# Graph edge stage: the low-part subtraction of VectorE between the big product and the one-hots of odd steps

**Trace summary.** The page is one execution under the profiler, slowest core; times in us unless marked ns, Lnnn a source line. Parts: engine busy times, 40 slices in busy tenths (PEclk is TensorE's granted clock), DMA queues, the critical chain, the costliest instruction groups (busy, mean ns, idle before and its releaser), DMA issues. The chain is left out here.

```text
span 2353.4 us, 58960 instructions
## 1 busy us (share of the span) xinstructions
PE 2086.7 (89%) x13709; PEld 1664.4 (71%) x13710; DVE 1816.8 (77%) x5089; ACT 1521.1 (65%) x3457; POOL 1287.0 (55%) x1272
## 2 busy tenths in 40 slices
PE   2786799999999999999999998785399999999998
PEld 1675466666666666666666665674399999999998
DVE  7566799999999999999999998676256656656654
ACT  0344688888888888888888886465254444554454
POOL 0454566666666666666666665266524524524422
PEclk6898899999999999999999999886699999999999
DMA  4554787878878777887888876654323233233222
GB/s 132 106 161 118 203 238 228 243 233 238 235 236 236 236 237 234 236 234 236 235 237 235 238 231 177 198 174 141 120 47 76 62 58 75 60 61 75 38 44 45
DMA packets 282771, 391.30 MB, mean 166 GB/s; under 512 B 74487, under 2 KB 212231, under 8 KB 282593
## 3 DMA queue, kind: packets, MB, share of 16 engines
q0 software_dynamic: 93216, 267.31, 40.0%
q1 hardware_dynamic: 182448, 117.02, 17.9%
q10 hardware_dynamic: 7056, 6.43, 0.9%
HBM read 333.89 MB, written 57.74 MB: 166 GB/s over the span
## 5 line engine op out<-in xcount | busy, mean ns | idle before, releaser
L1039 POOL DMA_INDIRECT kv_in<-kv_table,src_i x864 | 823.8, 953 | 399.7 <-issue 285.0
L1210 DVE TENSOR_TENSOR kv_in<-kv_in,dkv 128x1024 f32<-128x1024 f32 x432 | 524.1, 1213 | 0.2 <-issue 0.2
L1167 PE MATMUL agg_ps<-kv_in,onehot 128*128 128x256 f32 x1728 | 447.5, 381 | 1.3 <-DVE onehot L1225 1.2
L1078 ACT ACTIVATE dkv<-dkv 128x1024 f32<-128x1024 f32 x432 | 432.8, 1002 | 0.3 <-PE dkv L1127 0.3
L1889 POOL DMA_INDIRECT out_x<-weighed,row_i x106 | 164.6, 1553 | 404.1 <-DVEq L2071 373.9
L1997 ACT ACTIVATE h_ps<-h_ps,b_cols 128x256 f32<-128x256 f32 x424 | 171.7, 446 | 302.2 <-PE h_ps L1949 302.2
L1235 DVE CUSTOM_DVE_ANT_0 kv_in<-kv_in,q_ps 128x256 f32<-128x256 f32 x864 | 325.5, 413 | 0.2 <-DVE kv_in L1210 0.2
L1167 PEld LDWEIGHTS agg_ps<-kv_in,onehot 128*128 128x128 f32 x1728 | 297.3, 189 | 31.5 <-issue 2.3
L1225 DVE TENSOR_SCALAR onehot<-iota_free,meta_in,factor 128x128 f32<-128x128 f32 x864 | 262.3, 349 | 49.6 <-ACT factor L1094 45.1
L1151 PEld LDWEIGHTS q_ps<-q_hi,onehot_t 128*128 128x128 f32 x864 | 161.9, 187 | 179.8 <-issue 179.8
L1151 PE MATMUL q_ps<-q_hi,onehot_t 128*128 x864 | 268.1, 333 | 17.5 <-issue 16.7
(11 more groups left out here) (315 smaller groups left out, 4490.3 us busy)
## 6 DMA issues: line engine op xcount, KB each, us to landing
rel_in<-rel_rows SPq DMA_DIRECT2D x216, 128.0 KB
ea_in<-in_edge_attr_t SPq DMA_DIRECT2D x864, 32.0 KB
xs<-slot_x SPq DMA_DIRECT2D x55, 272.0 KB
kv_in<-kv_table,src_i POOLq DMA_INDIRECT x864
kv_table<-kv_out SPq DMA_DIRECT2D x49, 256.0 KB
w_raw<-in_w POOLq DMA_DIRECT2D x12, 1024.0 KB
agg<-in_x SPq DMA_DIRECT2D x7, 896.0 KB, 10.3
res_table<-agg ACTq DMA_DIRECT2D x49, 128.0 KB, 1.8
```

Of the source, the lines that this page charges most:

```text
L1039: pool.indirect_dma_start(kv_in[:, u, :], None, kv_table, bass.IndirectOffsetOnAxis(ap=src_i[:, h, u:u + 1], axis=0)) \
L1078: act.activation(dkv[:, p % 3, :, :], dkv[:, p % 3, :, :], ACT.Silu).then_inc(dkv_silu[p % 3], 1)
L1167: mm = pe.matmul(agg_ps[:, ds(slot, D)], onehot[:, p % 3, k, :], kv_in[:, 2 * p + k, D:2 * D], start=False, stop=(p == PAIRS - 1 and k == 1))
L1210: dve.tensor_tensor(kv, kv, dkv[:, p % 3, :, :], ALU.mult).then_inc(kv_made[p % 3], 1)
```

**Old kernel.**

- median of 3 runs: 2357.04 us (2354.9 to 2358.2)
- profiled execution: 2355.12 us, span 2353.4 us, granted TensorE clock 0.948
- PE busy: 2086.7 us, 89%
- DVE busy: 1816.8 us, 77%
- ACT busy: 1521.1 us, 65%
- POOL busy: 1287.0 us, 55%
- L1210, DVE, product of k and v with dkv: x432, 524.1 us, 1213 ns each
- L1078, ACT, SiLU of dkv: x432, 432.8 us, 1002 ns each

**Reference program.**

```python
q = x_norm @ Wq.T + bq
k = x_norm @ Wk.T + bk
v = x_norm @ Wv.T + bv
dk = jax.nn.silu(edge_attr @ Wdk.T + bdk)
dv = jax.nn.silu(edge_attr @ Wdv.T + bdv)
attn = jnp.sum(q[dst] * k[src] * dk, axis=1)
attn = jax.nn.silu(attn) * _cosine_cutoff(edge_weight)
msg = v[src] * dv * attn[:, None]
agg = jax.ops.segment_sum(msg, dst, num_segments=x.shape[0])
out = agg @ Wo.T + bo
```

**Change tried.** In each odd step VectorE issues `rest_of_edges`, the subtraction that makes `ea_lo`, directly after the product of k and v, ahead of the one-hots, the logits and the add. Before, it stood after these. Even steps and all other engines are as they were.

```diff
                 def steps(h, half, pairs, following):
                     for p in pairs:
                         products(h, half, p)
-                        one_hots(before(h, half, p, 1))
-                        logits(h, half, p)
-                        add(before(h, half, p, SUM_LAG - 1))
                         if p % 2:
                             if p + AHEAD < PAIRS:
                                 rest_of_edges(half, (p + AHEAD) // 2)
                             elif following:
                                 rest_of_edges(half + 1, (p + AHEAD - PAIRS) // 2)
+                        one_hots(before(h, half, p, 1))
+                        logits(h, half, p)
+                        add(before(h, half, p, SUM_LAG - 1))
```

**Forecast.** The prediction took TensorE to set the edge stage's pace, ScalarE and VectorE close behind. With the change, 216 loops of 7.0 us against 5.56 add 311 us, and the add into agg 7 us: predicted 2670 us, range 2610 to 2735.

**After the run.** Slower: a run takes 13.2% more time than it did.

The changed kernel takes 2666.98 us (median of 4 runs, 2662.13 to 2668.33) against 2355.97 us before (median of 4 runs, 2354.83 to 2358.2): 1.1323 times, 95% interval 1.131 to 1.1337, or 311 us slower. The number of instructions is the same, 58960, and so is the busy time of VectorE and ScalarE to within 8 us; TensorE's rose by 32 us, from 2086.7 to 2118.7. Most of what was added is waiting.

A forecast was written before the change was run, and what follows sets the result against it.

The forecast's parts named there:

- a loop through ScalarE and VectorE: Edge stage, odd steps: the moved subtraction waits for ScalarE's rounding and holds the logits ScalarE's next act needs; 311 us.
- The size of the loop: Edge stage, odd gate to odd gate: 7.0 us against 5.56 for two steps, 216 x 1.44 = 311 us.
- The add of finished blocks: Edge stage, VectorE's add into agg once in six steps: may lengthen the loop by 0.1 us, 7 us in all.
- What sets the pace before the change: Edge stage: TensorE, with ScalarE and VectorE close behind, 2.78 us a step or 5.56 us for two.
- TensorE's clock: Edge stage: TensorE is left with gaps but its clock holds; if it fell, the time would go above the range.
- The case for a faster kernel: Edge stage: rounding comes early enough, subtraction fills VectorE's 0.3 us waits; about 15 us gained, 2342 us; chance of faster 0.03.

**Why the prediction was right, and where it was off.**

**The main cause: a loop through ScalarE and VectorE, closed by one wait.** The prediction said that VectorE would reach the subtraction before ScalarE had rounded the edges, that the odd step's logits would be held behind it, and that ScalarE's next gate needs those logits. It was so. The wait ahead of the subtraction came in all 216 executions and added up to 385.2 us, where only 2 such waits, 11.2 us, were there before. The kernel went from 2355.97 to 2666.98 us. With the subtraction left in its new place but its dependence on ScalarE taken away, the edge stage took 1198.2 us from its first to its last SiLU, against 1203.3 before and 1518.9 with the change. The wait is the cause, and the place without the wait costs nothing.

**The size of the loop.** The prediction put the loop at 7.0 us for two steps, from stretches of the trace before. In the trace after, one such loop is 5.31 us of ScalarE from the odd gate to the end of the rounding, 0.03 to the subtraction, 0.34 to the one-hots, 0.51 to the logits, 0.76 for the logits and 0.13 to the next odd gate, 7.08 us. No stretch is more than 0.08 us from the one foreseen. From odd gate to odd gate, 203 of the 213 loops after 258 us took 7.02 us on average. The stage grew by 315.6 us against 311 foreseen.

**The add of finished blocks.** VectorE adds finished blocks to agg once in six steps, and 0.1 us was expected for each of these loops, 7 us in all. The 61 such loops at full clock took 7.05 us on average and the 142 without the add 7.01, which makes about 3 us. The forecast of 2670 us is also not quite its own sum, since 311 and 7 us on top of 2357 make 2675. That it was only 3 us high is partly luck, as this term was too large and the next one was left out.

**Why the idle time is larger than the loss.** The 385.2 us of wait exceed the 315.6 us by which the stage grew. VectorE had idle time before, too: 11.2 us in the two waits of the subtraction, and 45.1 us ahead of the one-hots, which waited for ScalarE's attention factors. After the change the latter is 1.2 us, as the subtraction's wait has swallowed it. A wait in the page is not the price of a change; the change of the period is.

**The order on ScalarE sets the price.** With the rounding moved between attention and SiLU, the two steps took 6.09 us and the kernel 2464.88 us. With the rounding at the very start of the even step they took 5.82 us and the kernel 2405.92 us. The kernel before, with its rounding at the start of the even step and the subtraction still at the step's end, took 2403.93 us. Thus the three places of the rounding give 7.05, 6.09 and 5.82 us, and at the last one VectorE's order no longer matters.

**What sets the pace before the change.** The prediction named TensorE, with the other two close behind. That holds at most for a part of the loops. Moving ScalarE's 0.40 us rounding ahead of the even step's factors, and nothing else, made the kernel 48 us slower (2403.93 against 2355.73 us). From odd gate to odd gate, the 143 loops without the add took 5.43 us on average in the kernel before and 5.73 with the rounding moved, and the 70 with the add took 5.91 and 6.01. In the loops without the add the delay of the factors, 0.31 us from the start of the rounding to that of the gate behind it, came through almost whole. So there the loop from the odd gate over the even gate, the factors, the one-hots and the logits already set the pace or was within about 0.01 us of it, although TensorE was busy for 98% of the time. What sets the pace of the loops with the add was not tested.

**TensorE's clock.** TensorE's busy share in the edge stage fell from 98% to 79 to 80%, and the prediction expected it to keep its clock in spite of the gaps. This step missed, at a small price. The windows of 200 us in the changed kernel show what was granted on average (busy us and counts by engine, then PEclk, DMA share, GB/s):

```profile
800.00:1000.00 200.00, 160.02 (x919) 108.28 (x920) 149.95 (x443) 132.74 (x312) 108.03 (x113) 0.98 0.65 186
1000.00:1200.00 200.00, 158.92 (x918) 106.94 (x916) 150.09 (x444) 132.81 (x312) 108.27 (x114) 0.99 0.65 187
1200.00:1400.00 200.00, 157.66 (x921) 106.61 (x921) 151.92 (x451) 133.41 (x314) 108.46 (x115) 1.00 0.66 188
```

It was 0.98 to 1.00 of full speed, so almost all of the time at the 2.4 GHz level. In between it fell ten times in the stage to 0.50, the 1.2 GHz level, for a few microseconds each time, which it never did in the kernel before between 300 and 1440 us. One of these falls shows in a window of 2 us:

```profile
409.00:411.00 2.00, 2.00 (x7) 1.17 (x7) 2.00 (x8) 1.70 (x4) 0.00 (x0) 0.50 0.38 117
```

It began just after TensorE had been idle for 1.63 us, as the timeline has it:

```profile
407.65 0.43 PE L1151 MATMUL q_ps<-q_hi,onehot_t 128*128 x1 [1.63 <-issue]
...
408.95 1.91 PE L1167 MATMUL agg_ps<-kv_in,onehot 128*128 128x256 f32 x4
...
412.41 1.01 ACT L1078 ACTIVATE dkv<-dkv 128x1024 f32<-128x1024 f32 x1 [0.82 <-PE dkv L1127]
```

Four matmuls of the messages took 1.91 us there, against 1.03 us at full clock, and then ScalarE's SiLU, which stands in the loop ahead of the rounding, waited 0.82 us for TensorE. The SiLU waited for TensorE 10 times in the whole kernel after, 8.3 us, and twice, 1.7 us, in the one before. The ten loops with a fall took 7.89 to 8.02 us, together 9 us more than the others would. That is about 9 of the 311 us. In the four runs of the changed kernel the shortest, 2662.13 us, also has the highest mean clock, 0.953, against 0.948 in the profiled one, 2668.03 us. Why the clock fell in these ten loops, while others have gaps of the same size, is not shown. No such fall came in the stage, from 300 to 1440 us, with the rounding at either of its earlier places.

**The case for a faster kernel was mis-sized, too.** The prediction gave it a small chance: if the subtraction only filled VectorE's waits for the factors, 15 us were to be gained in the stage, as TensorE's waits ahead of fetching the rows of q, 5.0 us in 400, would go. In the kernel without the dependence, the stage gained 5.1 us. Those waits did go, but TensorE's waits ahead of the projection grew. In 300 to 1440 us the former fell from 14.5 us to nothing and the latter rose from 10.5 to 19.1 us, so 5.9 us were left. VectorE's waits for the factors, up to 0.4 us each, stayed as well, since they end with ScalarE's factors, whatever VectorE does in the meantime.

**Program order, and no missing buffer.** The Trainium skill's page "TensorE: Matmul & The Clock Gate", section "Step-by-step: what each phase is for", states that TensorE is the only engine that reorders instructions. By that rule VectorE can't run the one-hots while the subtraction waits, and the trace agrees: in the changed kernel the factors for one odd step's one-hots were made from 1006.96 to 1007.44 us, yet the one-hots ran at 1009.06, behind the subtraction. The Trainium skill's page "Perfetto Trace Analysis", section "Optimization Strategy", says that the same gap repeating on the engine that should be saturated can mean that SBUF or PSUM has no room for the next tile. Here the trace has another cause for VectorE's gap that repeats 216 times: no buffer was added in any run, and moving one ScalarE instruction took most of it away.

**What to carry to other kernels.**

Before moving an instruction forward in one engine's program, find the end of what it waits for: here, in the trace before, the rounding ended only 0.02 to 0.04 us before the subtraction in its old place in 109 of the 214 steps after 255 us, 0.1 us before it in 34, and 0.65 us or more in the 71 where the add stood between. Its early place, 1.6 us sooner (1005.9 against 1007.50 us), thus meant a wait in every odd step. Then see whether what now stands behind it feeds the engine that it waits for; if so, add up the whole loop from the old trace's pieces and compare it with the present period, as the price is the difference in period times the number of turns. If the early place is wanted, the producer's order has to be moved too, and that has a price of its own (48 us here). And a clock that is high on average says little about a loop without slack: look for short falls, and for what waited behind them.

**What was not expected of the hardware.**

Nothing in the durations at full clock: the SiLU took 1002 ns in both kernels, and the subtraction 424 and 426 ns. The loops added up from the trace before were 7.0 us, and 6.06 to 6.15 us with the rounding between attention and SiLU, and the means measured were 7.05 and 6.09 us. TensorE with about 20% of idle time, in gaps of up to 1.6 us, kept a mean granted clock of 0.98 or more in the edge stage. Not expected were its ten short falls to the 1.2 GHz level, with each of which a loop whose length was added up from ScalarE's and VectorE's work alone became about 0.9 us longer.
